# Attention scores in a ring of three PSUM bank pairs, one block of 128-row matmuls per period

## The diff under test

The scores of both forms now share banks 0 to 5 as a ring of three pairs. The scores by query of all 16 heads are written at once into two pairs, the maximum is taken by two passes of 8 heads, and the scores by key of a block reuse one of these pairs as soon as its maxima are taken. In TensorE's program a period is: scores by query of the next block, values of the block two before, scores by key of this block with the maximum subtracted, and then all 128-row matmuls together: the turning back by row (lag 2), the turning of the output (lag 3), the output projection (lag 4), the turning of the input (4 ahead), the projections of queries and keys (3 ahead) and of the values. The loop body has six periods instead of four, and more buffers are held. Loads of the context are made six blocks ahead. The core of the diff; lines left out adapt indices and loads:

```diff
-        qs = qk[:, 0:2, 0:P]
-        kblk = qk[:, 2:4, :]
+        kblk = qk[:, 0:3, :]
+        qs = qk[:, 3, 0:3 * P].rearrange("p (a n) -> p a n", a=3)
...
-        dist4 = ff_flat[:, 0:24 * NC].rearrange("p (b c n) -> p b c n", b=2, c=4)
+        dist4 = sb("dist4", [P, 3, 4, 3 * NC], BF16)
...
-        a_ps = [ps[:, 0, :], ps[:, 1, :]]
-        b_ps = [ps[:, 2:4, :].rearrange("p a n -> p (a n)"), ps[:, 4:6, :].rearrange("p a n -> p (a n)")]
         front, back = ps[:, 6, :], ps[:, 7, :]
-        mT_ps = ps[:, 7, P:P + 64].bitcast(BF16)
-        v_ps = front[:, 2 * P:3 * P]
-        pv_ps, oT_ps, tr_ps = back[:, 0:2 * P], back[:, 0:P], back[:, 2 * P:4 * P]
-        o_ps = front[:, 3 * P:4 * P]
+        T_ps, q_ps, v_ps = front[:, 0:P], front[:, P:2 * P], front[:, 3 * P:4 * P]
+        pv_ps, mT_ps = back[:, 0:2 * P], back[:, 2 * P:2 * P + 64].bitcast(BF16)
+        oT_ps, o_ps, tr_ps = back[:, 0:P], back[:, P:2 * P], back[:, 2 * P:4 * P]
...
+        def no(I):
+            return 6 * I[0] + I[1]
+        def by(I, k):
+            return I[0], I[1] + k
+        def slot(I, m):
+            return I[1] % m
+        def nth_dma(name, s, I, m, per=1):
+            b = slot(I, m)
+            before = USES[f"{name}{b}"].index(s) * len(range(b, NB, m))
+            return 16 * per * (before + (6 // m) * I[0] + I[1] // m + 1)
...
+        def periods(eng, body, first, start, stop):
+            def peeled(n):
+                body((0, n), lambda k: 0 <= n + k < NB)
+            turns = 9
+            for n in range(start, first):
+                peeled(n)
+            with eng.Fori(0, turns) as t:
+                for k in range(first, first + 6):
+                    body((t, k), lambda k: True)
+            for n in range(first + 6 * turns, stop):
+                peeled(n)
+        def bank_of(I, g):
+            return 2 * slot(by(I, g // 2 - 1), 3) + g % 2
+        def pair_of(I, c):
+            b = bank_of(I, 2 * c)
+            return ps[:, b:b + 2, :]
...
+                def scores_by_query(I, has):
+                    if s in (1, 3):
+                        pe.wait_ge(S["bias_ready"], nth("bias_ready", s, no(I)))
+                    if s == 0:
+                        pe.wait_ge(S[f"b4_in{slot(I, 3)}"], nth_dma("b4_in", s, I, 3, 4))
+                    if has(-1):
+                        pe.wait_ge(S["max_ready"], nth("max_ready", s, no(by(I, -1)), 2, 2))
+                    if has(-2):
+                        pe.wait_ge(S["e_ready"], nth("e_ready", s, no(by(I, -2)), 1, 2))
                     pe.sem_inc(S["pe_step"], 1)
                     for m in range(4):
+                        for g in range(NG):
+                            of = slice(g * 32, g * 32 + 32)
+                            pe.matmul(ps[32 * m:32 * m + 32, bank_of(I, g), 0:HG * nk], identb[of, of],
+                                      bc(bias4(I)[of, m, :], HG), start=True, stop=False, skip_group_check=True)
+                    for g in range(NG):
                         of = slice(g * 32, g * 32 + 32)
+                        mm = pe.matmul(ps[:, bank_of(I, g), 0:HG * nk], high(qs[of, slot(I, 3), :]),
+                                       high(kblk[of, slot(I, 3), 0:HG * nk]),
+                                       start=False, stop=True, skip_group_check=True)
+                        if g % 2:
+                            mm.then_inc(S["a_ready"], 1)
                 def turn_max(I):
+                    pe.wait_ge(S["mparts_ready"], nth("mparts_ready", s, no(I), 2, 2))
+                    pe.transpose(mT_ps, mparts[:, slot(I, 2), :], identb[:]).then_inc(S["mT_out"], 1)
+                def bank(I, g):
+                    return ps[0:nk, bank_of(I, g), :]
+                def scores_by_key(I, has):
+                    if has(-1):
+                        pe.wait_ge(S["e_ready"], nth("e_ready", s, no(by(I, -1)), 2, 2))
+                    if has(1):
+                        pe.wait_ge(S["max_ready"], nth("max_ready", s, no(by(I, 1)), 1, 2))
+                    pe.sem_inc(S["pe_step"], 1)
                     parts = 3 if s == 0 else 1
                     for part in range(parts):
                         for m in range(4):
                             for g in range(NG):
                                 of = slice(g * 32, g * 32 + 32)
+                                mine = bank(I, g).rearrange("p (a n) -> p a n", a=HG)[:, :, 32 * m:32 * m + 32]
+                                mm = pe.matmul(mine, bias4(I, part)[of, m, :], bc(identb[of, of], HG),
                                                start=part == 0 and m == 0, stop=False, skip_group_check=True)
                     if s == 0:
                         mm.then_inc(S["b4_read"], 1)
                     for k in range(HG):
                         for g in range(NG):
                             of = slice(g * 32, g * 32 + 32)
+                            pe.matmul(bank(I, g)[:, k * P:(k + 1) * P], kblk[of, slot(I, 3), k * nk:(k + 1) * nk],
+                                      qs[of, slot(I, 3), :], start=False, stop=False, skip_group_check=True)
+                    pe.wait_ge(S["mT_ready"], nth("mT_ready", s, no(I)))
                     for k in range(HG):
                         for g in range(NG):
                             of = slice(g * 32, g * 32 + 32)
+                            mm = pe.matmul(bank(I, g)[:, k * P:(k + 1) * P], selb[of, k, 0:nk], mT[of, slot(I, 2), :],
                                            start=False, stop=True, skip_group_check=True)
                     mm.then_inc(S["b_ready"], 1)
...
                 def body(I, has):
+                    if has(1):
+                        scores_by_query(by(I, 1), lambda k: has(1 + k))
+                    if has(-3):
+                        pe.wait_ge(S["o_ready"], nth("o_ready", s, no(by(I, -3))))
+                    if s != 3 and has(-4):
+                        pe.wait_ge(S["oT_ready"], nth("oT_ready", s, no(by(I, -4))))
+                    if s != 3 and has(-5):
+                        pe.wait_ge(S["x_done"], nth("x_done", s, no(by(I, -5))))
+                    pe.sem_inc(S["pe_step"], 1)
+                    if has(-2):
+                        values(by(I, -2))
                     if has(0):
+                        turn_max(I)
+                        scores_by_key(I, has)
                     if has(-2):
+                        by_row(by(I, -2))
+                    if s != 3 and has(-3):
+                        pe.transpose(oT_ps, o_sb[:, slot(by(I, -3), 2), :], ident).then_inc(S["oT_out"], 1)
+                    if s != 3 and has(-4):
+                        pe.matmul(o_ps, oT[:, slot(by(I, -4), 2), :], wm[:, 3, :], start=True, stop=True
+                                  ).then_inc(S["wo_ready"], 1)
+                    if has(3):
+                        pe.wait_ge(S["xcT_ready"], nth("xcT_ready", s, no(by(I, 3))))
+                    if has(2):
+                        pe.wait_ge(S["q_ready"], nth("q_ready", s, no(by(I, 2))))
+                        pe.wait_ge(S["k_ready"], nth("k_ready", s, no(by(I, 2))))
+                    if has(-1):
+                        pe.wait_ge(S["vpad_ready"], nth("vpad_ready", s, no(by(I, -1))))
+                    pe.sem_inc(S["pe_step"], 1)
+                    if has(4):
+                        turn(by(I, 4))
+                    if has(3):
+                        project(by(I, 3))
                     if has(0):
+                        project_v(I)
                 pe.wait_ge(S["stage_go"], GO[s])
                 pe.wait_ge(S["stage_w_in"], W_IN[s])
+                periods(pe, body, 5, -4, NB + 4)
...
                 def body(I, has):
                     if has(0):
                         copy_max(I)
+                    if has(-2):
+                        copy_values(by(I, -2))
                     if has(0):
                         exps(I, 0)
+                    if s != 3 and has(-3):
+                        copy_out(by(I, -3), lambda k: has(-3 + k))
                     if has(0):
                         exps(I, 1)
+                    if has(4):
+                        front_written(I, has)
+                        copy_turned(by(I, 4))
                     if has(3):
+                        front_written(I, has)
+                        scale_q(by(I, 3))
+                    if has(6) and I[1] > -4:
+                        norm_in(by(I, 6), True)
                 act.wait_ge(S["stage_go"], GO[s])
+                for k in range(3):
+                    norm_in((0, k), False)
+                periods(act, body, 3, -4, NB + 3)
...
+                def maxima(I, c):
+                    dve.wait_ge(S["a_ready"], nth("a_ready", s, no(I), c + 1, 2))
+                    dve.tensor_reduce(negmax[:, slot(I, 2), 2 * HG * c:2 * HG * c + 2 * HG].rearrange("p (b a) -> p b a", b=2),
+                                      pair_of(I, c)[:, :, 0:HG * nk].rearrange("p b (a n) -> p b a n", a=HG),
```

(147 more changed lines are left out.)

308 lines of the change are left out of this document (105 added, 203 removed).

## The computation

```python
q = split_heads((x_norm @ Wq.T + bq) * scale)   # 128 queries, 16 heads of 8
k = split_heads(ctx @ Wk.T + bk)                # 120 keys
v = split_heads(ctx @ Wv.T + bv)
scores = einsum('bhqd,bhkd->bhqk', q, k) + bias # distances (0), masks (1, 3), causal (2, 4)
attn = softmax(scores, axis=-1)
out = einsum('bhqk,bhkd->bhqd', attn, v)
x = x + merge_heads(out) @ Wo.T + bo            # stage 3 has no Wo
```

## Where the time went without the edit

| what | value |
|---|---|
| time, median of 3 | 3304.86 us |
| profiled execution, span | 3300.3 us |
| TensorE matmul busy | 2709.1 us (82%) |
| VectorE busy | 2158.1 us (65%) |
| ScalarE busy | 1557.8 us (47%) |
| maximum passes (L1307), x1280 | 790.8 us, 659 ns each |
| exponentials (L941), x640 | 660.0 us, 1033 ns each |
| one period in stage 0 (L601 at 250.60 and at 256.89 us) | 6.29 us |
| one period in stage 1 (L572 at 700.02 and at 706.28 us) | 6.26 us |

### Profiler output for the unedited kernel

The page is one execution under the profiler, slowest core; times in us unless marked ns, Lnnn a source line. Parts: engine busy times, 40 slices in busy tenths (PEclk is TensorE's granted clock), DMA queues, the critical chain, the costliest instruction groups (busy, mean ns, idle before and its releaser), DMA issues.

```text
span 3300.3 us, 123504 instructions
## 1 busy us (share of the span) xinstructions
PE 2709.1 (82%) x46829; PEld 1872.5 (57%) x46829; DVE 2158.1 (65%) x6318; ACT 1557.8 (47%) x3530; POOL 738.4 (22%) x999
## 2 busy tenths in 40 slices
PE   2999985899988997999989599992899993229994
PEld 1777764677663444777744466661566662217773
DVE  5777769677766776777742577777677775702223
ACT  3555554455553334565553255557455553303331
POOL 1333310333320000000001232330000002755552
PEclk9999986899999998999989799996899995559997
DMA  7333341222240000000000111113100002112215
GB/s 213 86 84 84 82 126 50 55 52 52 49 140 1 0 0 12 11 10 10 11 2 0 20 20 20 21 21 92 36 21 21 22 20 73 49 44 74 63 42 165
DMA packets 247825, 161.41 MB, mean 49 GB/s; under 512 B 135893, under 2 KB 221819, under 8 KB 246663
## 3 DMA queue, kind: packets, MB, share of 16 engines
q1 hardware_dynamic: 238470, 145.67, 17.1%
q0 software_dynamic: 9216, 13.88, 1.3%
HBM read 107.89 MB, written 56.82 MB: 50 GB/s over the span
## 4 chain that ended last, share of the span: by engine, by line
PE 61%; DVE 18%; issue 10%; POOL 4%; ACT 3%; SPq 2%; DMA 1%; ACTq 1%; DVEq 0%; POOLq 0%
PE ps L586 10%; PE ps L523 7%; DVE negmax L1307 6%; PE ps L532 6%; PE ps L731 5%; PE ps L863 4%; PE ps L853 4%; POOL slots L1839 4%; PE ps L606 3%; PE ps L572 3%; PE ps L505 3%; DVE qk L1341 2%; PE ps L601 2%; DVE rec L1339 2%; PE ps L562 2%
## 5 line engine op out<-in xcount | busy, mean ns | idle before, releaser
L1307 DVE TENSOR_REDUCE negmax<-ps 128x4 f32<-128x480 f32 (+1 forms) x1280 | 790.8, 659 | 247.0 <-PE ps L532 230.4
L941 ACT ACTIVATE ex<-ps 120x1024 f32<-120x1024 f32 (+1 forms) x640 | 660.0, 1033 | 176.1 <-PE ps L572 176.0
L1790 POOL TENSOR_SCALAR ffb<-ffb 128x480 bf16<-128x480 int32 (+1 forms) x128 | 232.4, 1816 | 617.1 <-PE ps L572 489.2
L562 PE MATMUL ps<-qk 32*120 32x128 f32 (+1 forms) x10240 | 358.3, 278 | 0.0
L926 ACT COPY mT<-ps 128x128 bf16<-128x128 bf16 x320 | 85.2, 266 | 575.6 <-PE ps L538 575.6
L586 PE MATMUL ps<-ex,vpad 120*32 120x128 f32 (+1 forms) x10240 | 348.9, 277 | 2.3 <-issue 1.4
L562 PEld LDWEIGHTS ps<-qk 32*120 32x120 f32 (+1 forms) x10240 | 312.6, 183 | 0.0
L586 PEld LDWEIGHTS ps<-ex,vpad 120*32 120x32 f32 (+1 forms) x10240 | 261.4, 110 | 56.1 <-issue 53.2
L1839 POOL DMA_INDIRECT slots<-xw,slot_of x128 | 132.2, 1033 | 582.7 <-DVEq L1685 541.3
L1288 DVE SCALAR_TENSOR_TENSOR qk<-ps,cols,cpack 128x480 f32<-128x480 f32 (+1 forms) x320 | 228.8, 715 | 40.7 <-ACT qk L920 40.6
L532 PE MATMUL ps<-qk 32*128 32x480 bf16 (+1 forms) x1280 | 251.7, 388 | 2.3 <-DVE qk L1288 1.7
(11 more groups left out here) (242 smaller groups left out, 5044.9 us busy)
## 6 DMA issues: line engine op xcount, KB each, us to landing
ffb<-b_dram SPq DMA_DIRECT2D x256, 90.0 KB, 2.2
ctxT<-in_ctxT SPq DMA_DIRECT2D x256, 60.0 KB, 1.8
ffb<-in_mask SPq DMA_DIRECT2D x256, 60.0 KB, 1.9
slots<-xw SPq DMA_DIRECT2D x1, 10560.0 KB, 31.1
h_all<-slots SPq DMA_DIRECT2D x40, 264.0 KB, 2.8
z<-xw SPq DMA_DIRECT2D x1, 8192.0 KB, 24.5
b_dram<-bparts SPq DMA_DIRECT2D x64, 90.0 KB, 1.8
w_sb<-in_L_W SPq DMA_DIRECT2D x2, 2048.0 KB, 10.7
```

What stands on the lines that cost most here:

```text
L562: pe.matmul(bank(g)[:, k * P:(k + 1) * P], kblk[of, j, k * nk:(k + 1) * nk], qs[of, j, :], start=False, stop=False, skip_group_check=True)
L941: act.activation(ex[0:nk, j, c * 1024:(c + 1) * 1024], b_ps[c][0:nk, :], ACT.Exp).then_inc(S["e_ready"], 1)
L1307: dve.tensor_reduce(negmax[:, j, HG * g:HG * g + HG], a_ps[g % 2][:, 0:HG * nk].rearrange("p (a n) -> p a n", a=HG), AX.X, ALU.max, negate ...
L1790: pool.tensor_scalar(mask4[:, j, :, :].rearrange("p c n -> p (c n)"), raw[:, j, :, :].rearrange("p c n -> p (c n)"), 0.0, MASKED, ALU.is_e ...
```

## Measured

Run time went down by 3.6%.

The changed kernel takes 3184.52 us (median of 4 runs, 3177.7 to 3195.34) against 3304.63 us before: ratio 0.9637, 95% interval 0.9618 to 0.9657, 120 us faster. The profiled execution has a span of 3185.0 us.

What follows compares the result with a forecast made beforehand. It took TensorE's issue to bound the attention stages, VectorE and ScalarE behind. It counted 64 x 1.25 = 80 us gained and 20 us lost to filling and draining, yet predicted 3235 us, 8 times in 10 between 3135 and 3320 us.

Steps and rivals of the forecast that it cites:

- 80 us gained a launch: Attention stages, per block: nothing in stage 0, 0.45 us in stage 1, 0.15 in 2 and 4, 0.5 in 3; times 64.
- 20 us for filling and draining: Ends of the five attention stages: longer lags cost some 4 us more per stage to fill and drain, 20 us in all.
- TensorE's issue sets the period: Attention stages: TensorE is nearly always busy, so its issue bounds a block of 6.3 us, with VectorE and ScalarE behind it.
- TensorE alone needs 5.6 us: Attention stages after the change: TensorE's own need per block would be about 5.6 us, and 6.0 us in stage 0.
- the merged bias matmuls: Scores by query: sixteen bias matmuls over four row groups instead of twice eight over two, an estimated 0.2 us saved per block.
- the score matmuls: Scores by query: four score matmuls side by side on TensorE, another 0.2 us saved per block.
- fewer changes of shape: TensorE in the attention stages: fewer changes between 32-row and 128-row work, about 0.2 us saved per block.
- the wait for the divided values: Stage 1: TensorE's one wait per block, before the turning of the divided values, 0.40 us, would be saved.
- 6.0 us for stage 0: Stage 0: the time TensorE alone would need per block after the change.
- The ring of waits at 5.85 us: First exponential, output copy, four VectorE operations, first-pair maximum, scores by key, maximum subtracted: about 5.85 us, 6.3 in stage 0.

## Review

### Why the prediction was right, and where its steps failed

The forecast was 3235 us, between 3135 and 3320; measured were 3184.5 us, a gain of 120 us where 70 were forecast. By its own sum, 80 us gained a launch less 20 us for filling and draining, it should have said 3245 us.

**The main cause** is that TensorE gets through the same matmuls of a period sooner in the attention stages 1 to 3. From before to after, the period falls from 6.01 to 5.18 us in stages 1 and 2 and from 6.05 to 4.87 us in stage 3, and these three stages together become 159 us shorter. One part was isolated: the sixteen bias matmuls of the scores by query, sent out over all four row groups, take about as long as eight over two did before (0.42 against 0.40 us). With two row groups at a time again, in the same place, TensorE waits for nothing that the profile names in stages 1 and 2; a period takes 5.44 us there, 5.23 in stage 3, and the whole kernel 3267.3 us. That is 0.26 to 0.36 us a period more; the edit adds some 0.6 us of TensorE's work, and the rest of it fills waits that the changed kernel has. What remains of the gain goes with the 128-row matmuls standing in one block with longer lags; that is read from start-to-start times and was not isolated. With that block cut in two the gain of stages 1 and 2 is gone (6.02 and 5.99 us, 3351.1 us in all), but this does not price the block: the moved matmuls came to stand ahead of the exponential, in the ring of waits that is described below, and lengthened it by 0.80 us. Nor can the two runs' losses be added up.

**TensorE's issue sets the period: right for the kernel before, no longer quite right after.** Work taken from TensorE shortened the period, as forecast. But in stage 1 of the changed kernel TensorE waits 0.28 us a period before the product with the values and 0.07 us before the scores by key, so that its own work is an estimated 4.8 us of the 5.18. In the kernel before it was some 5.9 of the 6.01, so TensorE's work fell by about 1.0 us, of which 0.83 shows. VectorE's work matters only through the ring: four maximum passes instead of two, some 0.12 us more work a period, made the periods of stages 1 to 3 longer by 0.04 to 0.11 us.

**TensorE alone needs 5.6 us: too high.** The forecast took 0.2 us for the merged bias matmuls, 0.2 us for the score matmuls, 0.2 us for fewer changes of shape and 0.4 us for the wait for the divided values off a period of 6.3 us. That is 1.0 us and leaves 5.3, not 5.6; its 6.0 us for stage 0 does not follow either. In stage 1 the 6.3 us were one long period (6.26); the mean there is 6.01. And the 0.40 us wait does not come once a block: the trace of the kernel before shows it in every fourth block, once a turn of its loop of four, and 0.08 to 0.09 us in the others. The median period of stage 1 went from 5.96 to 5.09 us. By start-to-start medians, the 128-row matmuls with their starts went from 1.93 to 1.65 us, the score matmuls by key, with the wait behind them that the longer lags removed, from 1.18 to 0.92 us, and the scores by query with the subtraction of the maximum from 1.51 to 1.24 us. The Trainium skill says in "TensorEngine Tiling (Array Packing)", section Key Properties, that a change of the tiling mode drains TensorE; the trace agrees in kind: a 128-row projection is followed 0.22 us later by the next of its form and 0.31 us later by a 32-row matmul, though waits on semaphores stand between these two as well.

**The ring of waits at 5.85 us: there, but shorter than forecast.** The forecast's ring goes from the first exponential over the copy of the attention output, four VectorE operations, the maximum of the first pair and the scores by key to the next exponential. One round in the changed kernel took 5.31 us, from 760.06 to 765.37 us, and in 0.23 us of it VectorE waited for TensorE, so that the ring itself is some 5.1 us. The forecast added busy times of pipelined operations. From start to start, the exponential and the copy take 1.21 us up to the first VectorE operation, not 1.29; the four VectorE operations 0.93 us from the first start to the last end, not 1.1; bias, scores and maximum by key 0.24, 0.92 and, up to the next exponential, 0.47 us, where 0.3, 1.09 and 0.55 were added; and the hand-overs are inside these. TensorE's longest wait is not for the maximum, where the forecast closed the ring, but for the divided values, which the same four VectorE operations yield: the product with the values starts 0.30 us after them in most periods of stage 1. So the ring does hold the period there, as forecast, but some 0.7 us lower. Stages 2 and 4 were forecast to gain 0.15 us a period; stage 2 gained 0.83.

**The loop's code was not in the forecast at all.** The loop body grew from four periods to six. In stage 0 that is 2006 recorded TensorE instructions a turn instead of 1343; the profile then shows nine code fetches of 16 KB a turn, idle times of TensorE that no engine explains, a period at the turn of 9 to 12 us, and a granted clock of 0.93 to 0.97 over each 100 us of the stage. Stage 0 became slower, from 6.23 to 6.85 us. Two runs show that it is the code. The kernel before with only its loop lengthened to six periods takes 3440.6 us, 4.3% more, all of it in stages 0 and 4 (7.90 and 7.38 us). The changed kernel with 384 recorded instructions a turn fewer in stage 0 (two of three bias parts left out, in TensorE's program alone) runs it in 5.17 us, without a fetch in 36 periods, and takes 3081.9 us; the matmuls left out are 0.45 us of the 1.67 us saved.

**In stage 4 it depends on where the code lies.** Its loop is as long as those of stages 1 and 2 (1620 recorded instructions), but fetched code in every second turn: 6.24 us a period. With 128 instructions put ahead of the stage, it ran at 5.19 us without a fetch, and the kernel took 3146.3 us. So the place decided there; that nothing else does is not shown, for with two row groups at a time the loop has as many recorded instructions and fetched in five turns of six. The change would have brought more without fetching: stage 0 has undisturbed periods of 5.5 us.

The Trainium skill says in "Runtime: NRT & Kernel Launch", section Instruction fetch mechanics, that TensorE has an instruction memory of 128 KiB, or 2048 instructions, refilled in 16 KiB blocks. The trace agrees in kind for stage 0: 2006 recorded instructions are close to that, and their loop moved nine pieces at every turn. The same section says that a taken branch to a target outside the current window of two blocks forces a fetch; here loops of 1343 to 1632 recorded instructions, over five blocks long, ran with no fetch in several stages, so there the measurement decides.

**Filling and draining: more than forecast.** The forecast took 20 us for the longer lags. The span less the five stages' lengths (first to last turning of the maxima) went from 1382.6 to 1393.5 us, 11 us more. The ends inside the stages became slower too: stages 1 to 3 together last 20 us longer than 63 of their mean periods each, where before they did not. How much of this is lags and how much code brought in for the ends was not parted.

So the forecast stood partly by luck, because two misses went against each other: per period it forecast 1.25 us over the five stages, and 2.14 us were measured, of which stages 1 to 3 are 2.84 and stages 0 and 4 take 0.70 away. Had only stage 0 run without fetching, the time would have been outside the range: an estimate is the 3081.9 us of the run without fetches there, with 64 x 0.45 us for the matmuls that it leaves out, some 3111 us.

### What to carry to other kernels

When a loop body grows, count the instructions of the busiest engine in one turn, and look at the code queue of the profile inside the stage, not at its ends: fetches there together with idle times put down to "issue" meant in this case that the loop's code was brought in again, and the loss lay at the turns. Small matmuls that use a quarter of the rows were best sent out here for all four row groups in turn, and work that waits for no other engine belonged where the others read the banks that are needed next, outside the ring of waits. Work out a ring from start-to-start times, not from busy times, and read a period and a wait over several turns of the loop: one period can be the odd one of four.

### What the runs showed of the hardware that was not expected

Some ten recorded instructions a turn more in every stage, or 128 once ahead of stage 4, took that stage's loop from fetching in every second turn to no fetch; the stage became 50 and 58 us shorter. A run that compares two edits can be off by that without either edit having anything to do with it: the four maximum passes came out 31 us faster though they made three stages slower. And the stall at a turn costs more than its idle time: in the kernel before with the loop of six, TensorE's idle time put down to issue is 37.8 us from 130 to 480 us, while seven periods in that stretch took 13.3 to 13.6 us, over 7 us longer than the others, and three more took 10.7 us; the granted clock fell to its lower level, 1.2 GHz, in a stretch at each turn, for 17.1 us from 167.1 us on in one and for 10.2 us from 218.3 us on in the next. In the first of these the product with the values took 1.94 us (at 177.04 us), and behind it 1.08 us (at 186.43 us).
